# Mixture-of-experts stage: six weight buffers, first loads during routing, scatter one gather later

## What was changed

Six buffers of weights instead of two, owned by the caller, so that they live through both phases. `route` issues the loads of experts 0 to 5 behind the stores of row tiles 3 to 8, and waits for them at its end. `experts` loads the others, each as soon as the expert six before it has been multiplied; its pipelines repeat six steps instead of two, with ten written out ahead of the loop. GpSimd's program has a gather and the scatter of the expert five before it, instead of four.

```diff
+DEEP, START = 6, 10
+def rounds(expert, buf):
+    return expert // DEEP if isinstance(expert, int) else (expert - buf) // DEEP
+def load_gate_up(sp, t, gu, e):
+    return sp.dma_start(gu[:], t["gate_up"][ds(e, 1), :, :].rearrange("e (c p) f -> p (e c) f", p=P))
+def load_down(sp, t, dn, e):
+    w = t["down"][ds(e, 1), :, :].rearrange("e i h -> (e i) h")
+    return sp.dma_start(dn[:, 0, :], w[0:P, :]), sp.dma_start(dn[0:INTER - P, 1, :], w[P:INTER, :])
-def route(nc, t, token_of):
+def route(nc, t, token_of, gu, dn):
...
                     if n % 2 and n >= 5:
                         store_weights(n // 2 - 2)
+                    if 3 <= n < 3 + DEEP:
+                        load_gate_up(sp, t, gu[n - 3], n - 3).then_inc(ahead_in, 16)
+                        for part in load_down(sp, t, dn[n - 3], n - 3):
+                            part.then_inc(ahead_in, 16)
...
                 sp.wait_ge(dump_out, 16)
+                sp.wait_ge(ahead_in, 48 * DEEP)
...
-        gu = [ph.sb(f"gu{b}", [P, HC, 2 * INTER]) for b in range(2)]
-        dn = [ph.sb(f"dn{b}", [P, 2, H]) for b in range(2)]
...
                 def load_gu(e, b):
-                    sp.wait_ge(g_full, e + 1)
+                    if isinstance(e, int) and e < DEEP:
+                        return
+                    sp.wait_ge(g_full, e - DEEP + 3)
+                    load_gate_up(sp, t, gu[b], e).then_inc(gu_in[b], 16)
                 def load_dn(e, b):
-                    sp.wait_ge(y_full, e + 1)
+                    if isinstance(e, int) and e < DEEP:
+                        return
+                    sp.wait_ge(y_full, e - DEEP + 3)
...
-                pipeline(sp, [(0, load_gu), (1, load_dn)], E, 2)
+                pipeline(sp, [(0, load_gu), (1, load_dn)], E, START, DEEP)
...
-                pipeline(pool, [(0, gather), (4, scatter)], E, 6)
+                pipeline(pool, [(0, gather), (5, scatter)], E, 6)
...
-                pipeline(pe, [(0, turn), (1, up), (2, down)], E, 2)
+                pipeline(pe, [(0, turn), (1, up), (2, down)], E, START, DEEP)
...
-                pipeline(act, [(2, split_weights), (1, gate), (2, out)], E, 2)
+                pipeline(act, [(2, split_weights), (1, gate), (2, out)], E, START, DEEP)
...
-                pipeline(dve, [(0, turn), (0, shares), (0, next_indices), (2, split_weights), (1, product), (2, targets)], E, 2)
+                pipeline(dve, [(0, turn), (0, shares), (0, next_indices), (2, split_weights), (1, product), (2, targets)], E, START, DEEP)
...
-        route(nc, t, token_of)
-        recycle(nc)
-        experts(nc, t, token_of)
+        with ExitStack() as early:
+            gu = [early.enter_context(nc.sbuf_tensor(f"gu{b}", [P, HC, 2 * INTER], F32)) for b in range(DEEP)]
+            dn = [early.enter_context(nc.sbuf_tensor(f"dn{b}", [P, 2, H], F32)) for b in range(DEEP)]
+            route(nc, t, token_of, gu, dn)
+            recycle(nc)
+            experts(nc, t, token_of, gu, dn)
```

More of the change, by code:

```diff
@@ L1146, in route @@
         dense_ready, weight_ready, dump_out = ph.sem("dense_ready"), ph.sem("weight_ready"), ph.sem("dump_out")
+        ahead_in = ph.sem("ahead_in")
         weight_out = [ph.sem(f"weight_out{b}") for b in range(2)]
@@ L1424, in _, with experts @@
                     done(dve.scalar_tensor_tensor(token_of[:, :, h], unused[:], spare[:, h:h + 1], rows_of[:, h, :], ALU.mult, ALU.add))
-def experts(nc, t, token_of):
+def experts(nc, t, token_of, gu, dn):
     IA, IB = P, INTER - P
@@ L1455, in experts @@
         const = ph.sem("const")
-        gu_in = [ph.sem(f"gu_in{b}") for b in range(2)]
-        dn_in = [ph.sem(f"dn_in{b}") for b in range(2)]
+        gu_in = [ph.sem(f"gu_in{b}") for b in range(DEEP)]
+        dn_in = [ph.sem(f"dn_in{b}") for b in range(DEEP)]
         xe_in = [ph.sem(f"xe_in{b}") for b in range(2)]
@@ L1472, in load_gu @@
                 def load_gu(e, b):
-                    sp.wait_ge(g_full, e + 1)
-                    sp.dma_start(gu[b][:], t["gate_up"][ds(e, 1), :, :].rearrange("e (c p) f -> p (e c) f", p=P)).then_inc(gu_in[b], 16)
+                    if isinstance(e, int) and e < DEEP:
+                        return
+                    sp.wait_ge(g_full, e - DEEP + 3)
+                    load_gate_up(sp, t, gu[b], e).then_inc(gu_in[b], 16)
                 def load_dn(e, b):
-                    sp.wait_ge(y_full, e + 1)
-                    w = t["down"][ds(e, 1), :, :].rearrange("e i h -> (e i) h")
-                    sp.dma_start(dn[b][:, 0, :], w[0:IA, :]).then_inc(dn_in[b], 16)
-                    sp.dma_start(dn[b][0:IB, 1, :], w[IA:INTER, :]).then_inc(dn_in[b], 16)
-                pipeline(sp, [(0, load_gu), (1, load_dn)], E, 2)
+                    if isinstance(e, int) and e < DEEP:
+                        return
+                    sp.wait_ge(y_full, e - DEEP + 3)
+                    for part in load_down(sp, t, dn[b], e):
+                        part.then_inc(dn_in[b], 16)
+                for b in range(DEEP):
+                    sp.sem_inc(gu_in[b], 16)
+                    sp.sem_inc(dn_in[b], 32)
+                pipeline(sp, [(0, load_gu), (1, load_dn)], E, START, DEEP)
             @block.gpsimd
@@ L1525, in turn @@
                 def turn(e, b):
+                    b %= 2
                     pe.wait_ge(xe_in[b], visits(e, b) * (16 * CT) + 16 * CT)
@@ L1533, in up @@
                 def up(e, b):
-                    pe.wait_ge(gu_in[b], visits(e, b) * 16 + 16)
+                    w, b = b, b % 2
+                    pe.wait_ge(gu_in[w], rounds(e, w) * 16 + 16)
                     pe.wait_ge(t_read, e + 2)
@@ L1538, in up @@
                         for k in range(HC):
-                            mm = pe.matmul(ps_g[b][:, n, :], gu[b][:, k, lo:hi], xeT[b][:, k, :], start=(k == 0), stop=(k == HC - 1))
+                            mm = pe.matmul(ps_g[b][:, n, :], gu[w][:, k, lo:hi], xeT[b][:, k, :], start=(k == 0), stop=(k == HC - 1))
                     mm.then_inc(g_full, 1)
                 def down(e, b):
-                    pe.wait_ge(dn_in[b], visits(e, b) * 32 + 32)
+                    w, b = b, b % 2
+                    pe.wait_ge(dn_in[w], rounds(e, w) * 32 + 32)
                     pe.wait_ge(dn_low_ready, 2 * e + 2)
@@ L1549, in down @@
                         slots = slice(c * P, (c + 1) * P)
-                        pe.matmul(ps_y[:, c, :], hid[b][:, slots], dn[b][:, 0, :], start=True, stop=False)
+                        pe.matmul(ps_y[:, c, :], hid[b][:, slots], dn[w][:, 0, :], start=True, stop=False)
                         pe.matmul(ps_y[:, c, :], split[b][:, slots], dn_high[b][:], start=False, stop=False)
@@ L1566, in split_weights @@
                 def split_weights(e, b):
-                    act.wait_ge(dn_in[b], visits(e, b) * 32 + 32)
+                    w, b = b, b % 2
+                    act.wait_ge(dn_in[w], rounds(e, w) * 32 + 32)
                     act.wait_ge(y_full, e + 1)
                     for half in (slice(0, IB), slice(P - IB, P)):
-                        act.activation(dn_high[b][half, :], dn[b][0:IB, 1, :], ACT.Copy).then_inc(dn_high_ready, 1)
+                        act.activation(dn_high[b][half, :], dn[w][0:IB, 1, :], ACT.Copy).then_inc(dn_high_ready, 1)
                 def out(e, b):
+                    b %= 2
                     act.wait_ge(y_full, e + 3)
@@ L1598, in split_weights @@
                 def split_weights(e, b):
+                    w, b = b, b % 2
                     dve.wait_ge(dn_high_ready, 2 * e + 2)
                     for half in (slice(0, IB), slice(P - IB, P)):
-                        dve.tensor_tensor(dn_low[b][half, :], dn[b][0:IB, 1, :], f32(dn_high[b][0:IB, :]), ALU.subtract).then_inc(dn_low_ready, 1)
+                        dve.tensor_tensor(dn_low[b][half, :], dn[w][0:IB, 1, :], f32(dn_high[b][0:IB, :]), ALU.subtract).then_inc(dn_low_ready, 1)
                 def product(e, b):
+                    b %= 2
                     dve.wait_ge(y_full, e + 1)
```

## What the kernel has to compute

```python
logits = x @ router_weight.T                       # [2048, 64]
topw, topi = top_k(softmax(logits), 8);  topw /= sum(topw)
# pos: place of a token within its expert, in token order; places from 256 on are dropped
xe = zeros((E, 256, 512)).at[flat_e, pos].set(x_rep, mode='drop')
g, u = split(einsum('ech,ehf->ecf', xe, gate_up_proj), 2)   # gate_up_proj [64, 512, 384]
ye = einsum('eci,eih->ech', silu(g) * u, down_proj)         # down_proj [64, 192, 512]
y = sum over k of topw * ye[flat_e, pos]
x = layernorm(x + y)
```

## Baseline

| | |
|---|---|
| time, median of 3 runs | 2770.02 us (2763.41 to 2770.52) |
| profiled execution's own time | 2765.82 us |
| its span in the profile | 2764.0 us, mean granted clock 0.952 |
| PE busy | 2458.4 us (89%) |
| DVE busy | 1742.6 us (63%) |
| ACT busy | 1190.4 us (43%) |
| POOL busy | 1642.8 us (59%) |
| DMA moved | 330.08 MB, mean 119 GB/s |
| expert weights, issue to landing (median) | 6.1 us gate and up (768 KB), 4.4 us down |

### Its profile

How to read it: one execution, slowest core, us unless ns; L and a number is a source line. 1 busy time by engine, 2 the same in 40 slices (tenths; PEclk the granted TensorE clock), 3 DMA queues, 4 the chain that set the end, 5 groups by cost and what they waited for, 6 DMA issues and landing times. The chain is left out here.

```text
span 2764.0 us, 42240 instructions
## 1 busy us (share of the span) xinstructions
PE 2458.4 (89%) x16082; PEld 1264.2 (46%) x16082; DVE 1742.6 (63%) x2574; ACT 1190.4 (43%) x1549; POOL 1642.8 (59%) x711
## 2 busy tenths in 40 slices
PE   8899999999999999867699999999595788888888
PEld 3344444444444444335577777777352222222244
DVE  5767677766776777149555444444266877777457
ACT  1105555555555555624133333333221465556633
POOL 1006999988988989831256656565136376458633
PEclk9999999999999999989699999999797999999998
DMA  6523435343543343553399999999711000000032
GB/s 224 192 58 82 93 83 124 82 96 83 125 107 87 85 92 66 115 170 124 114 254 255 244 242 248 239 252 246 209 68 39 16 9 19 11 13 5 9 111 84
DMA packets 160680, 330.08 MB, mean 119 GB/s; under 512 B 19728, under 2 KB 72592, under 8 KB 151056
## 3 DMA queue, kind: packets, MB, share of 16 engines
q0 software_dynamic: 39696, 145.77, 24.7%
q1 hardware_dynamic: 120832, 182.17, 20.3%
HBM read 180.30 MB, written 79.17 MB: 94 GB/s over the span
## 5 line engine op out<-in xcount | busy, mean ns | idle before, releaser
L677 DVE TENSOR_REDUCE at_top<-at_pair 128x2 f32<-128x1024 f32 x512 | 622.4, 1221 | 270.4 <-PE at_pair L511 270.4
L369 POOL TENSOR_TENSOR at_acc<-at_acc,at_prob 128x2048 f32<-128x2048 f32 x155 | 721.1, 4652 | 101.7 <-DMA at_prob<-at_prob 78.5
L615 ACT ACTIVATE at_prob<-at_pair 128x1024 f32<-128x1024 f32 x512 | 523.2, 1026 | 490.6 <-PE at_pair L533 467.7
L533 PE MATMUL at_pair<-at_q,at_k 64*128 64x512 f32 x2048 | 416.2, 486 | 0.0
L1005 DVE TENSOR_REDUCE at_top<-at_pair 128x2 f32<-128x1024 f32 (+3 forms) x320 | 329.9, 1060 | 115.2 <-PE at_pair L895 58.8
L981 ACT ACTIVATE at_prob<-at_pair 128x1024 f32<-128x1024 f32 (+3 forms) x320 | 281.2, 896 | 216.5 <-PE at_pair L882 116.1
L511 PE MATMUL at_pair<-at_k,at_q 64*128 64x512 f32 x2048 | 342.7, 416 | 12.8 <-issue 8.4
L1539 PE MATMUL ex_ps_g<-ex_xeT,ex_gu 128*128 128x256 f32 x1536 | 346.3, 382 | 0.0
L1509 POOL DMA_INDIRECT mid_x2sum<-ex_y,ex_to x128 | 206.1, 1610 | 210.5 <-issue 158.2
L1539 PEld LDWEIGHTS ex_ps_g<-ex_xeT,ex_gu 128*128 128x128 f32 x1536 | 290.0, 192 | 37.7
L547 PE MATMUL at_ps_v<-at_prob,v 128*32 128x512 f32 x2048 | 274.1, 607 | 2.6 <-ACT at_both L621 2.6
(11 more groups left out here) (238 smaller groups left out, 3200.8 us busy)
## 6 DMA issues: line engine op xcount, KB each, us to landing
at_prob<-at_prob POOLq DMA_DIRECT2D x65, 1024.0 KB, 7.4
ex_gu<-in_gate_up SPq DMA_DIRECT2D x64, 768.0 KB, 6.1
mid_qk<-at_k SPq DMA_DIRECT2D x64, 256.0 KB
ex_dn<-in_down SPq DMA_DIRECT2D x64, 256.0 KB, 4.4
at_k<-mid_qk SPq DMA_DIRECT2D x8, 1024.0 KB, 8.4
at_q<-mid_qk SPq DMA_DIRECT2D x32, 256.0 KB, 6.5
at_q<-mid_qk SPq DMA_DIRECT2D x128, 64.0 KB, 5.6
mid_ctx<-at_ctx SPq DMA_DIRECT2D x32, 256.0 KB, 2.3
```

The lines of the kernel that those rows point to most:

```text
L369: pool.tensor_tensor(acc[u % 2][:], acc[u % 2][:], prob[s % NP][:], ALU.add).then_inc(pool_done, 1)
L533: mm = pe.matmul(to[:, r, :], k[g % 2][p][at, kt * P:(kt + 1) * P], q[u % 3][p][o][at, :], start=False, stop=(o == 1))
L615: act.activation(prob[s % NP][:, 2 * p:2 * p + 2, :], bank("score", 2 * s + p)[:], ACT.Exp, scale=D ** -0.5).then_inc(exp_done, 1)
L677: dve.reduce_max(top[u % 2][:, 2 * p:2 * p + 2, j, part], bank("top", n)[:], AX).then_inc(top_done, 1)
```

## Expected

It took GpSimd's loop of scatter issue and landing, over 9 us, to bound the experts' stage; gains of 3, 2 and 6 us less 1 us for routing summed to -10 to -11 us: 2759 us, range 2736 to 2774.

## Timing with the edit

New time over old: 1.0089, so slower.

| | before | after |
|---|---|---|
| time, median of 10 runs | 2769.73 us (2762.87 to 2773.79) | 2792.69 us (2773.76 to 2809.12) |
| ratio | | 1.0089, 95% interval 1.0064 to 1.0114 |
| profiled execution's own time | 2765.82 us | 2773.76 us |
| its span | 2764.0 us | 2772.0 us |

The kernel became 0.9% slower, and its executions spread over 35 us where those of before spread over 11. The profiled execution is the fastest of the ten: what its trace shows is the mildest form of the loss.

What follows compares the result with a forecast made beforehand.

Steps and rivals of the forecast that it cites:

- What bounds the stage: Experts' stage: about 9.1 us a turn against TensorE's possible 8.70, some 25 us lost to waits on GpSimd's scatters.
- the loop of GpSimd: Experts' stage: scatter issue (3.5 us) and landing (6.3 us) make a loop of over 9 us, gathers behind it.
- busy DMA engines: Experts' stage: the landing is slow because the DMA engines are 0.98 busy at 254 GB/s.
- The change does not cut this loop: Experts' stage: weights still load one expert per step and GpSimd still alternates gather and scatter, so the loop stays.
- jitter: Experts' stage: a gather in front of its scatter takes out some jitter, 0.1 us a step, 6 us gained.
- The small gains: Experts' stage and routing: earlier first turn 3 us, last steps 2 us, against perhaps 1 us paid in routing.
- The first gathers without weights beside them: Start of experts' stage: gathers no longer share DMA with two experts' weights; first turn about 3 us earlier.
- Routing: Routing phase, DMA at 0.16 busy late: pays perhaps 1 us for the early weight loads.
- The last steps without weights: End of experts' stage: last six steps without weight traffic, 4 more than before at 0.5 us, 2 us gained.
- The way to the other side: Experts' stage: first scatter a gather later, deeper weights queue slows each landing by 0.2 us; loop gives 12 us more, 2782 us.
- the fast case: Experts' stage: deeper buffers let the weights yield to the gathers, the whole 25 us come back, about 2742 us.

## Afterwards

### Why the prediction was wrong

The prediction was 2759 us, 10 us faster; measured were 2792.69 us, ratio 1.0089 (1.0064 to 1.0114).

**What bounds the stage: right, its reason not.** The prediction named the loop of GpSimd: issue a scatter, wait for it to land, issue the next, with the gathers behind it. In the traces time and loop go together: scatters 9.91 us apart in the middle of the stage (1545 to 1890 us) with the change, 9.34 without. But it put the slow landing down to busy DMA engines. Over the same stretch their share was 0.89 with the change, 0.95 before and 0.98 in the variant with the load's release moved (below), while the rest of the loop, from the end of a scatter's issue to the next scatter's start, was 6.14, 5.83 and 5.54 us. A shorter loop moves more in the same time, so this does not turn the cause round; but busy engines alone do not make the landing slow. It also read the rest off one scatter, as 6.3 us; the average was 5.83.

**"The change does not cut this loop": the step that failed.** From the fact that gather and scatter still alternate, the prediction concluded that their order mattered only for jitter, worth 6 us of gain, and put at nothing what the loop's length would do. Moving the scatter one gather later, and nothing else, cost 1.39% (2804.66 us). With gathers ahead of scatters, TensorE no longer waits for its gather. It runs ahead at 8.70 us a step for 18 steps after the first two. From the seventh expert on both buffers of outputs are still taken when an output is due, so that ScalarE's output, and VectorE's copy of the scatter's targets, wait for a scatter to land (234.7 us and 135.6 us of such waits; before, none and one of 2.1 us). When the slack between them is used up, from about 1545 us, TensorE waits at the end of that chain (34.2 us, before 4.1). That ties each TensorE step to a landing, and so puts the 768 KB gate and up load 0.5 to 5.1 us behind a scatter's start, where it mostly stood 0.3 to 3.2 us ahead of one before: onto the very transfer that everyone waits for. Where it came 1.5 to 3.3 us behind the start, the rest was 6.84 us, otherwise 5.6 to 5.7.

This is the main cause, and each link was taken away by itself. Six buffers of outputs and targets remove the wait, and the whole change then takes 2758.87 us, ratio 0.9968. With the wait left in and only the weight loads' release moved, from the end of a gate and up product to the end of a down product, it takes 2769.66 us, ratio 0.9999. Against the kernel with six buffers and the scatter in its old place (2764.23 us) the later scatter costs 28.5 us, and moving the load gives 23.0 of them back. The Trainium skill, "DMA: Bandwidth & Descriptors", section "Queues, rings and completion order", says that a DMA engine goes round the queues that have work, a packet at a time. The trace fits that, in that the rest fell from 6.14 to 5.54 us when the load stood elsewhere, but does not show it; why 1.5 to 3.3 us is the worst place stays open.

**The terms of the loop.** Of the 0.57 us that it grew in the middle of the stage, 0.31 is rest and 0.26 issue: the second half of a scatter's issue takes 1.83 us instead of 1.57 when VectorE's subtraction of the down weights already runs as it starts. That was so in all 54 such halves of the trace, and in none of the 7 in which the subtraction began only afterwards, 0.1 to 1.3 us into it; in the kernel before it began 0.9 us or more into it, if at all, and the halves took 1.57 us. The Trainium skill, "GPSIMD Engine Reference", section "Specifications", has GpSimd share its SBUF interfaces with VectorE, contended by VectorE instructions with two SBUF inputs. This subtraction has two. The trace agrees in part: the issue was back at 1.57 us with the subtraction cut to 32 columns, but a subtraction that starts later beside the same issue costs it nothing. The shorter issue gave only 8 us of the 23 (2784.71 us in four runs, ratio 1.0052, 1.0034 to 1.0070, which just meets the whole change's interval), and with the load's release moved the issue stayed at 3.77 us while the time of before was reached. So in the whole change the landing decides, and the issue adds to it. With two buffers of weights and the later scatter the one trace, the fastest of five runs, has the longer issue and an average rest of 5.83 us, as before; there the issue is the larger term.

**The small gains: right as far as they show.** The first gathers without weights beside them: predicted 3 us, the first wait of TensorE in the stage is 10.33 us instead of 13.23. Routing: predicted a cost of 1 us, from its first projection to the last token index it takes 142.4 us instead of 140.8. The last steps without weights: predicted 2 us; scatters that start after 1890 us come 8.28 us apart with the change, 8.70 before, over eight to ten of them. With the scatter put back and the six buffers kept, all this together is worth 5.5 us, 0.14% (2764.23 us, ratio 0.9986, 0.9974 to 0.9998).

**The way to the other side.** The prediction's slow case, 2782 us, had a slower landing in it, by 0.2 us, but blamed the deeper queue of weights. Six buffers alone made the kernel faster. And the fast case, 2742 us, in which the weights yield and TensorE runs at 8.70 us throughout, was not reached by any variant; 2750.91 us was the best single run. That the variant with six buffers of outputs lands on the predicted 2759 us is luck: its gain does not come from the jitter that the prediction counted on.

**What stays open.** The profiled execution of the whole change shows 8 us of the median's 23. Its scatters are fast up to 1545 us and slow after; whether the others begin to wait earlier or land later was not seen in a trace.

### What to carry to other kernels

When a change relaxes one wait, look for the wait that catches the engine next, and for what that engine's new phase sets off: here a transfer was released by a product, the product now hung on a landing, and the transfer came to lie on the landing it slowed. A serial chain of DMAs is shortened by keeping other loads out of its landing: by moving their release (23 us here) as well as by more buffers, which free them from the chain (34 us). And a releaser that the profile names can be a sibling of the real one: two starts always 0.82 to 0.85 us apart point to a common cause.

### What the runs showed of the hardware that was not expected

The second half of a scatter of 256 rows with addition (128 rows of 512 numbers) took 1.57 us to issue by itself, and 1.83 us when a VectorE subtraction of two SBUF tiles (64x512, two instructions of 0.7 us) was already running as it started; when the subtraction started only during the issue, it took 1.57 us. From the end of its issue to the next scatter's start it took 4.5 us when no weights were loaded any more (the last six scatters), 5.8 us on average beside the loads of the kernel before, and 6.84 us when a load of 768 KB was queued 1.5 to 3.3 us behind its start. With the gate and up load at one fixed place between scatters, the runs of the kernel spread over 9 us, with its place wandering behind the scatter's start over 35; the kernel before spread over 11, so the place is not shown to be the reason.
